# Turned one-hots of an attention step: one compare on VectorE, or eight quarter passes on ScalarE

### What is the reference?

```python
def _gnn_layer(x, edge_index, Wq, bq, Wk, bk, Wv, bv, Wskip, bskip, gamma, beta):
    n = x.shape[0]
    src, dst = (edge_index[0], edge_index[1])
    q = (x @ Wq + bq).reshape(n, HEADS, D)
    k = (x @ Wk + bk).reshape(n, HEADS, D)
    v = (x @ Wv + bv).reshape(n, HEADS, D)
    logits = jnp.einsum('ehd,ehd->eh', q[dst], k[src]) / jnp.sqrt(jnp.float32(D))
    seg_max = jax.ops.segment_max(logits, dst, num_segments=n)
    expv = jnp.exp(logits - seg_max[dst])
    denom = jax.ops.segment_sum(expv, dst, num_segments=n)
    attn = expv / denom[dst]
    agg = jax.ops.segment_sum(attn[:, :, None] * v[src], dst, num_segments=n)
    ...
```

### Which lines change?

VectorE's single compare of a step's 16 turned one-hots is dropped. ScalarE makes them in four quarters of four slots each, in two passes: Abs of the node's number less `dlrow`, then Relu of one less that. The eight instructions of a step stand at fixed places in ScalarE's program, among the copies of sums. `oht_set` now counts quarters: `fetch` waits for its own quarter, and the next load of `dlrow` waits for all four.

```diff
--- before.py
+++ after.py
@@ -1915,6 +1915,8 @@
                      "ends_set", "ends_in", "cross_chain", "cross_set", "starts_in", "start_chain", "mt_set", "mt_turned",
                      "grown_set", "factor_set", "at_first_set", "factors", "grow_set", "corrected", "less_set",
                      "weight_set", "apart_set", "oh_ready", "oh_rear", "msg_set", "product", "taken", "cleared", "blank_set"))
+                turned_far = sem("a_turned_far")
+                QUARTER = U // 4
                 block = ph.enter_context(nc.Block())
                 reason = "a slot's block is below BLOCKS"
 
@@ -1935,7 +1937,7 @@
                 def _(sp):
                     brk_flat = brk_d.rearrange("s e -> (s e)").rearrange("(o f) -> o f", o=1)
                     for c in range(STEPS):
-                        wait_count(sp, oht_set, c)
+                        wait_count(sp, oht_set, 4 * c)
                         sp.dma_start(dlrow[:, :, :].rearrange("p k e -> p (k e)"),
                                      dlr_d.rearrange("s e -> (s e)").rearrange("(o f) -> o f", o=1)
                                      [0:1, c * U * P:(c + 1) * U * P].broadcast_to([P, U * P])).then_inc(row_in, 16)
@@ -1956,7 +1958,7 @@
                         if i >= STEPS:
                             return
                         p = PR * i + j
-                        pe.wait_ge(oht_set, i + 1)
+                        pe.wait_ge(oht_set, 4 * i + 2 * j // QUARTER + 1)
                         wait_count(pe, multiplied, p - PQ + 1)
                         where = load_at(0, U * i + 2 * j, 2, PE_ONLY, (BLOCKS - 1) * QW)
                         for k in range(2):
@@ -2057,6 +2059,23 @@
                             nc.scalar.activation(total[:, bass.ds(banks["to"][k % 8], VW)],
                                                  pm[:, bass.ds(banks["of"][k % 8], VW)], ACT.Copy).then_inc(taken, 1)
 
+                    def turned_apart(i, n):
+                        if i >= STEPS:
+                            return
+                        if n == 0:
+                            act.wait_ge(row_in, 16 * (i + 1))
+                            wait_count(act, q_set, PR * (i - 1))
+                        at = slice(n * QUARTER, (n + 1) * QUARTER)
+                        nc.scalar.activation(oht[:, i % 2, at, :], dlrow[:, at, :], ACT.Abs, scale=-1.0, bias=number[:, 0:1])\
+                            .then_inc(turned_far, 1)
+
+                    def turned_one_hots(i, n):
+                        if i >= STEPS:
+                            return
+                        act.wait_ge(turned_far, 4 * i + n + 1)
+                        part = oht[:, i % 2, n * QUARTER:(n + 1) * QUARTER, :]
+                        nc.scalar.activation(part, part, ACT.Relu, scale=-1.0, bias=ones[:, 0:1]).then_inc(oht_set, 1)
+
                     def apart(c, lo, hi):
                         if not 0 <= c < STEPS:
                             return
@@ -2074,6 +2093,9 @@
 
                     act.wait_ge(blank_set, 1)
                     act.wait_ge(cleared, 9)
+                    for n in range(4):
+                        turned_apart(0, n)
+                        turned_one_hots(0, n)
                     for i in range(STEPS + 2):
                         c, e = i - 1, i - 2
                         on = 0 <= c < STEPS
@@ -2089,11 +2111,13 @@
                         take(e, 10, 11)
                         apart(c, 2, 4)
                         take(e, 11, 12)
+                        turned_apart(i + 1, 0)
                         if on:
                             act.wait_ge(grown_set, c + 1)
                             wait_count(act, at_first_set, c)
                             nc.scalar.activation(factor[:, :], grown[:, :], ACT.Exp, scale=SCALE).then_inc(factor_set, 1)
                         take(e, 12, 13)
+                        turned_one_hots(i + 1, 0)
                         apart(c, 4, 6)
                         if on:
                             act.wait_ge(factors, c + 1)
@@ -2101,19 +2125,26 @@
                             nc.scalar.activation(grow[:, :], p_grow, ACT.Copy).then_inc(grow_set, 1)
                         take(e, 13, 14)
                         apart(c, 6, 8)
+                        turned_apart(i + 1, 1)
                         take(e, 14, 15)
                         one_hots(c)
+                        turned_one_hots(i + 1, 1)
                         take(e, 15, 16)
+                        turned_apart(i + 1, 2)
                         if on:
                             act.wait_ge(less_set, c + 1)
                             wait_count(act, msg_set, PR * c)
                             nc.scalar.activation(wx[:, :, :], less[:, :, :], ACT.Exp, scale=SCALE).then_inc(weight_set, 1)
                             take(c, 0, 2)
+                        turned_one_hots(i + 1, 2)
+                        if on:
                             take(c, 2, 4)
+                        turned_apart(i + 1, 3)
                         if i < STEPS:
                             act.wait_ge(lt_turned, i + 1)
                             wait_count(act, scanned, i)
                             nc.scalar.activation(LT[:, :], pl, ACT.Copy).then_inc(lt_set, 1)
+                        turned_one_hots(i + 1, 3)
                         if on:
                             take(c, 4, 6)
                             take(c, 6, 8)
@@ -2140,14 +2171,6 @@
                         nc.vector.tensor_reduce(L[:, i % 2, 2 * j:2 * j + 2, :],
                                                 qk[:, p % 2, :, :].rearrange("p k (n d) -> p k n d", d=HD), AX.X, ALU.add)\
                             .then_inc(reduced, 1)
-
-                    def turned_one_hots(i):
-                        if i >= STEPS:
-                            return
-                        dve.wait_ge(row_in, 16 * (i + 1))
-                        wait_count(dve, q_set, PR * (i - 1))
-                        nc.vector.tensor_scalar(oht[:, i % 2, :, :], dlrow[:, :, :], number[:, 0:1], None, ALU.is_equal)\
-                            .then_inc(oht_set, 1)
 
                     def one_hots(c):
                         wait_count(dve, product, U * c)
@@ -2243,7 +2266,6 @@
                                                     L[:, half, :, :].rearrange("p k n -> p (k n)"), pmt, ALU.subtract)\
                                 .then_inc(less_set, 1)
                         reduce(i, 5)
-                        turned_one_hots(i + 1)
                         if on:
                             at = load_at(1, U * c, 1, DVE_ONLY, 3 * BANK)[0]
                             dve.wait_ge(grow_set, c + 1)
@@ -2278,7 +2300,6 @@
                     dve.wait_ge(cleared, 9)
                     nc.vector.tensor_tensor(pen_f[:, :], pen_f[:, :], link8[:, 0:SLOTS], ALU.add).then_inc(cleared, 1)
                     dve.wait_ge(cleared, 10)
-                    turned_one_hots(0)
                     for i in range(STEPS + 2):
                         step(i)
                     dve.wait_ge(product, SLOTS)
```

### What did one profiled run look like?

The page is one execution under the profiler, slowest core; times in us unless marked ns, Lnnn a source line. Parts: engine busy times, 40 slices in busy tenths (PEclk is TensorE's granted clock), DMA queues, the critical chain, the costliest instruction groups (busy, mean ns, idle before and its releaser), DMA issues. The chain is left out here.

```text
span 1881.8 us, 34563 instructions
## 1 busy us (share of the span) xinstructions
PE 1575.8 (84%) x9047; PEld 1140.3 (61%) x9048; DVE 1264.3 (67%) x2615; ACT 738.5 (39%) x1827; POOL 684.1 (36%) x749
## 2 busy tenths in 40 slices
PE   3589999879978389999497788888888888619998
PEld 2367777646646356666375555555655655418887
DVE  8789666522216722222596899999999997784993
ACT  3565555430003122222242344454444545646332
POOL 7300000003000022221643777777777772635100
PEclk9799999989996599999798799999999999869999
DMA  5322332126573011122455777777777772401002
GB/s 162 30 101 111 124 123 107 75 81 217 191 258 137 31 56 64 64 64 59 138 172 178 232 235 228 229 227 227 240 230 229 222 228 61 129 1 38 0 0 69
DMA packets 110860, 252.40 MB, mean 134 GB/s; under 512 B 23070, under 2 KB 62355, under 8 KB 110299
## 3 DMA queue, kind: packets, MB, share of 16 engines
q0 software_dynamic: 39456, 126.82, 23.2%
q1 hardware_dynamic: 62607, 115.31, 17.6%
q10 hardware_dynamic: 8652, 8.43, 1.5%
HBM read 198.15 MB, written 52.75 MB: 133 GB/s over the span
## 5 line engine op out<-in xcount | busy, mean ns | idle before, releaser
L1987 PE MATMUL a_pm<-a_msg,a_oh 128*128 128x264 f32 x832 | 274.3, 442 | 0.1
L2057 ACT ACTIVATE a_total<-a_pm x416 | 162.3, 390 | 256.4 <-PE a_pm L1987 221.1
L1930 POOL DMA_INDIRECT early<-kv_d,src_i x198 | 200.6, 1013 | 107.4 <-issue 53.0
L1964 PE MATMUL a_pq<-a_Q,a_oht 128*128 x1248 | 199.8, 292 | 19.9 <-DVE a_oht L2149 5.6
L311 PE MATMUL b_pc<-G,X 128*128 128x384 bf16 x925 | 196.4, 326 | 0.0
L575 ACT ACTIVATE X<-b_pb 128x400 bf16<-128x400 f32 x296 | 148.6, 504 | 107.8 <-PE b_pb L915 107.4
L1964 PEld LDWEIGHTS a_pq<-a_Q,a_oht 128*128 128x128 bf16 x1248 | 122.5, 100 | 108.2 <-issue 75.6
L747 DVE TENSOR_TENSOR early<-iota_k,slot_key 128x1600 bf16<-128x1600 bf16 x148 | 146.3, 989 | 53.4 <-PE b_pb L915 53.2
L915 PE MATMUL b_pb<-early,oh_b 128*128 128x200 bf16 x1184 | 153.2, 253 | 13.0 <-DVE early L747 11.2
L1930 POOL DMA_INDIRECT X<-kv_d,src_i x130 | 134.0, 1031 | 39.9 <-issue 36.3
L1987 PEld LDWEIGHTS a_pm<-a_msg,a_oh 128*128 128x128 f32 x832 | 129.2, 196 | 29.6 <-issue 3.0
(11 more groups left out here) (421 smaller groups left out, 3104.6 us busy)
## 6 DMA issues: line engine op xcount, KB each, us to landing
cg_d<-X SPq DMA_DIRECT2D x33, 800.0 KB, 3.3
c_ring<-cg_d SPq DMA_DIRECT2D x33, 800.0 KB, 4.3
a_dlrow<-dlr_d SPq DMA_DIRECT2D x26, 512.0 KB
m_w<-in_L_ffn_W SPq DMA_DIRECT2D x16, 512.0 KB, 9.0
y_d<-m_y SPq DMA_DIRECT2D x56, 128.0 KB, 1.7
kv_d<-a_kv SPq DMA_DIRECT2D x26, 260.0 KB, 2.2
a_brk<-brk_d SPq DMA_DIRECT2D x416, 4.0 KB
X<-in_x ACTq DMA_DIRECT2D x2, 3072.0 KB
```

Source lines behind the costliest of these rows:

```text
L1930: pool.indirect_dma_start(kvr[g % KV // 2][:, g % 2, :], None, kv_d[:, :], bass.IndirectOffsetOnAxis(ap=src_i[:, g:g + 1], axis=0))\
L1964: done = nc.tensor.matmul(pq[p % PQ][:, k, :], oht[:, i % 2, 2 * j + k, :], q_rows[:, m * D:][:, bass.ds(where[k], D)], start=(k == 0 and ...
L1987: nc.tensor.matmul(pm[:, bass.ds(banks["at"][k % 8], VW)], oh[:, k, :], msg[:, s % MSGS, :], start=False, stop=False, skip_group_check=Tru ...
L2057: nc.scalar.activation(total[:, bass.ds(banks["to"][k % 8], VW)], pm[:, bass.ds(banks["of"][k % 8], VW)], ACT.Copy).then_inc(taken, 1)
```

### How fast was the old version?

| | |
|---|---|
| median of 3 runs | 1887.75 us (1886.36 to 1889.99) |
| the profiled execution | 1883.52 us, span 1881.8 us |
| attention loop, roughly 1017 to 1570 us of the span | 26 steps |
| whole span: PE, DVE, ACT, POOL busy | 84%, 67%, 39%, 36% |

### What happened to the run time?

Change in run time: +0.53%.

The changed kernel takes 1897.31 us (median of 5 runs, 1895.95 to 1899.53) against 1887.75 us before: 9.6 us slower, ratio 1.0053, 95% interval 1.0037 to 1.0069. The profiled execution has a span of 1895.5 us, 13.7 us more than before; 1.75 us of that lie ahead of the attention loop, where nothing was changed (the first load of `dlrow` was issued at 1014.26 us instead of 1012.51). The profiled execution before, 1883.52 us, was 4.2 us shorter than its median, which is why the two spans lie further apart than the medians.

A forecast was written before the change was run, and what follows sets the result against it. VectorE was taken as the fullest engine, held up by ScalarE's later factor and weights: 0.9 to 1.4 us a step, less regained waits, 0.8 us net, 26 times, 21 us more, so 1908 us, range 1872 to 1932.

The forecast's parts named there:

- Bound: Attention loop: VectorE is the fullest engine, 183.3 of 200 us; freed of its compare, 0.73 us a step, it would wait longer.
- Durations: ScalarE's passes over 512 columns: one takes about 0.7 us, some 0.66 in a row with others, 5.3 us a step.
- Factor: ScalarE's factor, which VectorE uses: one pass ahead of it makes VectorE wait about 0.5 us.
- Weights: ScalarE's weights, 0.4 us of slack before VectorE's first message: five passes make them at least 1.3, some 1.75 us later.
- The step that failed: Attention loop: 0.9 to 1.4 us more a step, less what is regained, 0.8 us net, 26 times, 21 us.
- the waits for the logits' copy: Later waits in a step that shrink and give back 0.3 us a step of the loss.
- Later load of node numbers: The load of the node numbers, issued later, has some 6 us to land, which should do.
- The other side: Passes slide into ScalarE's waits, weights keep their slack, VectorE's 0.73 us comes off every step: 1869 us; chance of faster 0.25.

### Why was the prediction right in direction, in part in mechanism, and too high?

- **Main cause, as measured.** The eight passes of 0.71 us are not too much work for ScalarE; what costs is that some of them stand ahead of results that the other engines wait for. With three of them moved (the first Abs behind the factor, the third behind the weights, the last Relu behind the two `ends`) and ScalarE's work unchanged, the kernel took 1879.1 us against 1886.2 before, where the change as made took 1897.3 against 1887.75. At full TensorE clock a step of the loop takes 21.24 us before, 22.01 changed, 21.17 with the three moved. Whether each of the three moves is needed was not tried.
- **Bound.** It was said that VectorE is the fullest engine but that its compare stands right ahead of a wait, so that its 0.73 us would not come off the path. Right: the wait for TensorE's last sum behind it grew from 0.86 to 1.45 us a time, and with a further 0.67 us of work put on VectorE at that place of the changed kernel the step stayed at 22.01 us. The compare cut to 16 columns with no pass added (its later steps work on old one-hots) gave 1876.4 us, 0.5% faster than before, but only 0.16 us a step at full clock. GpSimd, which the prediction did not look at, leaves little to gain either: in a stretch of 200 us of the kernel before it is busy 153.7 us with 151 gathers, and with the 0.3 us between two gathers that makes 199 us. In the kernel with the short compare its 16 gathers of a step fill about 21.1 us, as long as its steps. Whether they or the sum keep the step from getting shorter was not tried.
- **Durations.** A pass was put at 0.7 us from passes over 128 and 1,024 columns; it took 0.71. The Trainium skill, "ScalarE: Activation LUTs", section "What ACT_TABLE_LOAD costs", gives for an activation with a bias operand about 280 ns and 0.833 ns a column; for 512 columns that makes an estimate of 707 ns, which the trace's median of 712 ns bears out.
- **Factor.** A wait of about 0.5 us was forecast. VectorE waited 8.6 us over 22 waits, 0.39 each; the instruction that uses it came 1.89 us behind `a_picked` instead of 1.41.
- **Weights.** They were to come 1.3 to 1.75 us later, and with the factor to cost 0.9 to 1.4 us a step, which leaves 0.4 to 0.9 for them. Counted from `a_picked` they came about 1.1 us later (0.5 of it from the factor), but VectorE waited only 0.31 us for them, since the last sum held it up until just before. Factor and weights together are 0.70 us.
- **The step that failed** is the price of a step, 0.8 us net, times 26, which gave 21 us against 9.6 measured. In the two profiles the 23 inner steps became 10.8 us longer, 0.47 us each. The waits for factor and weights are 0.70 us where 0.9 to 1.4 was laid out. Off them come the waits for the logits' copy, 6.2 us over 22 steps, 0.28 each as forecast. But these were no part of an ordinary step: all six stand in the six of 23 inner steps that ran at a granted clock of 0.92 and took 22.39 us, and in the changed kernel no inner step lost its clock. Told by kinds of steps, it is 23 x 0.77 = 17.7 us less 6 x 1.15 = 6.9. The rows that show it, single steps of 21.2 and of 22.2 to 22.7 us, were in the trace; the sum was laid out on one step and one mean.
- **Luck.** That 0.8 us net lies near the 0.77 us by which a step at full clock grew is chance: such steps had no wait for the copy to give back, and the two waits priced come to 0.70.
- **What was missed.** Only the factor and the weights were named as results of ScalarE that release VectorE at a cost. The copies of sums, and behind them the `ends`, are a third. With the two Abs moved, the waits for factor and weights were gone and a step still took 21.85 us; the last Relu stood ahead of the copies and the `ends`, and with it moved too the step took 21.17. In the changed kernel the `ends` were just as late behind the logits' copy (4.13 us, 3.65 before), so the two priced waits were not the only thing in the way. How much each is worth there by itself wasn't shown.
- **Later load of node numbers.** It was said to have time enough. Right but for the start: the changed kernel waits for it 13.8 us, in three waits, all before 1049 us, while the loop starts up; the first weights came 41.9 us behind the first issue of that load instead of 39.7, which is 2.2 us.
- **The other side** (the passes slide into ScalarE's idle time and VectorE's relief comes off every step, 1869 us) did not come about in this order of the program. With three passes placed otherwise the kernel takes 1879 us, faster than before, though VectorE's relief still turns mostly into waiting for the sum (28.9 us in 400, 15.5 before).

### What carries over to other kernels?

On an engine that works in order, cost added work by what stands behind it in the program until the next place where the engine idles, and list every result that others wait for, also those that go through a third engine; ScalarE's mean busy share of 49% said nothing here. When two waits are removed and the time hardly moves, lay the steps of the two traces over each other: the first instruction that begins later shows the next one. Count how many steps of the kernel before ran at a lower clock, and which waits stand in those steps alone, before a gain or loss per step is multiplied. List the engines that have no idle time at all, also where their busy share looks low: GpSimd's 77% here leaves only the 0.3 us between two gathers.

### What did the runs show of the hardware?

- TensorE's clock fell in some steps and not in others of the same program. Stretches of 1 us of the kernel before (the third number from the right is the granted clock):

```profile
1312.00:1313.00 1.00, 0.95 (x8) 0.49 (x6) 0.47 (x2) 0.49 (x2) 0.93 (x1) 1.00 0.76 189
1313.00:1314.00 1.00, 0.28 (x3) 0.09 (x1) 1.00 (x2) 0.39 (x1) 0.69 (x2) 1.00 0.67 205
1314.00:1315.00 1.00, 0.33 (x2) 0.32 (x3) 0.96 (x3) 0.00 (x0) 0.69 (x2) 1.00 0.89 252
1315.00:1316.00 1.00, 1.00 (x5) 0.52 (x5) 1.00 (x2) 0.37 (x1) 0.69 (x2) 0.84 0.82 134
1316.00:1317.00 1.00, 1.00 (x6) 0.71 (x6) 1.00 (x3) 0.41 (x2) 0.90 (x1) 0.50 0.66 198
...
1319.00:1320.00 1.00, 1.00 (x7) 0.71 (x6) 0.68 (x2) 0.18 (x1) 0.91 (x1) 0.95 0.97 391
```

Before it fell to 0.50, the lower of the two levels (1.2 of 2.4 GHz), TensorE had been busy 0.28 and 0.33 of two successive microseconds; it was full again in the course of the stretch from 1319. The Trainium skill, "TensorE: Matmul & The Clock Gate", section "What's actually happening", states that the records of three kernels held only these two levels; the stretches at 0.50 and 1.00 agree, and the 0.84 and 0.95 between them are stretches that hold a change. The same lull of about 1.4 us stands in every step (1.35 us from 1321.86 in the changed kernel, where the clock did not fall in any inner step), so the lull alone does not decide it. Between six and none of 23 inner steps were hit, in the profile of one execution each; why a step is hit was not settled. The mean granted clock of the whole span, which is on record for every execution, points the same way as the profiles: 0.927 to 0.931 in the five executions of the changed kernel, 0.923 to 0.929 in the five with three moved passes, 0.918 to 0.926 in the 35 later ones of the kernel before. So the kernel before does lose its clock more often, and a part of the 0.38% that the kernel with three moved passes is faster comes from that; its size (two steps hit instead of six, some 5 us) rests on one profile each.
- GpSimd's gathers took 1.02 us on average before and 1.06 in the kernel with both Abs moved, with 0.3 us between them, so that 16 of them fill 16 x 1.32 = 21.1 and 16 x 1.36 = 21.8 us of a step, in both kernels within 0.15 us of the step at full clock. Beyond these 0.3 us GpSimd's idle time between 1100 and 1500 us was 9.8 us in the changed kernel and 8.2 in the one with extra work on VectorE, where it waited for VectorE's messages to free a buffer, and 0.4 us or less in the six others. In the changed kernel:

```profile
1323.07 0.94 POOL L1932 DMA_INDIRECT early<-kv_d,src_i  x1 [1.08 <-DVE a_msg L2191]
```

In the kernel with both Abs moved VectorE waited 8.2 us in 400 for gathered rows. Its 11 steps without such a wait took 21.69 us, the 11 with one 21.97, so waiting for rows is at most a part of what holds it. What the step would be with faster gathers was not tried.
- Part of a gather's length is VectorE's doing. Each of the 24 gathers of the kernel before, of the changed one and of the one with both Abs moved that began while VectorE's compare over 1,024 columns (`a_oh`, 1.21 us) was under way lasted until 0.82 us behind the end of that compare: 1.44 us mostly before, 2.01 us mostly in the changed kernel, where it began earlier in the compare, against 0.95 us for most others.

```profile
1317.87 1.21 DVE L2155 TENSOR_TENSOR a_oh<-lane,dl 128x1024 f32<-128x1024 f32 x1
...
1318.46 1.44 POOL L1930 DMA_INDIRECT early<-kv_d,src_i  x1 [0.30 <-issue]
```
